# A ViT tower with routed experts: scatters tracked by even and odd pair, two stages written out without loops

### What does this kernel compute?

```python
h = _L0_tok_ref(x, L0_tok_W, L0_tok_b)
h = jnp.concatenate([jnp.broadcast_to(cls_tok, (h.shape[0], 1, h.shape[2])), h], axis=1)
h = h + _L0_attn_ref(_layernorm(h), ...)
h = h + _L0_ffn_ref(_layernorm(h), ...)      # routing and experts
h = h + _L1_attn_ref(_layernorm(h), ...)
h = h + _L1_ffn_ref(_layernorm(h), ...)

def _L0_ffn_ref(x, Wg, bg, W1, b1, W2, b2):
    gate_logits = jnp.einsum('bte,en->btn', x, Wg) + bg
    top = jnp.argmax(gate_logits, axis=-1)
    h = jax.nn.gelu(jnp.einsum('bte,neh->nbth', x, W1) + b1[:, None, None, :], approximate=False)
    y = jnp.einsum('nbth,nhe->nbte', h, W2) + b2[:, None, None, :]
    return jnp.einsum('nbte,btn->bte', y, jax.nn.one_hot(top, 4, dtype=x.dtype))
```

### What was edited?

The one semaphore of the scatters becomes two, one for even and one for odd pairs. GpSimd waits before pair i for the scatters of the pairs of the same parity before it, that is up to i-2. VectorE's two waits on the scatters are rewritten for the two semaphores: pair i-4 before it overwrites a buffer of normalised tokens, pair i-2 before it overwrites a buffer of row numbers. The helper that ran the middle steps in a loop now writes every step out, on all engines of the routing and expert stages, so that every wait there is against a constant; `wait_apart`, where the value is a constant, leaves out its extra semaphore increment.

```diff
-def pipeline(eng, items, depth, lead, step, unroll=UNROLL):
+def pipeline(items, depth, step, unroll):
-    steps = items + depth - 1
-    full = lead + (items - 2 - lead) // unroll * unroll
-    for s in range(lead):
+    for s in range(items + depth - 1):
         step(s, s % unroll)
-    with eng.Fori(lead, full, unroll) as s:
-        for u in range(unroll):
-            step(s + u, u)
-    for s in range(full, steps):
-        step(s, s % unroll)
...
-        picks, onehot_done, rank_ps, ranks, scattered = sem("picks"), sem("onehot_done"), sem("rank_ps"), sem("ranks"), sem("scattered")
+        picks, onehot_done, rank_ps, ranks = sem("picks"), sem("onehot_done"), sem("rank_ps"), sem("ranks")
+        scattered = [sem(f"scattered{u}") for u in range(2)]
...
                     wait_apart(pool, ranks, RANKS * (i + 1), passed_pool)
-                    wait_apart(pool, scattered, 64 * i, passed_pool)
+                    at_least(pool, scattered[i % 2], 64 * (i // 2))
                     for j in range(4):
                         n = P if j % 2 == 0 else T1
                         nc.gpsimd.indirect_dma_start(out=sorted_x, out_offset=bass.IndirectOffsetOnAxis(ap=row_i[p % 2][0:n, j:j + 1], axis=0),
-                                                     in_=xn[p][0:n, j], in_offset=None).then_inc(scattered, 16)
-            pipeline(pool, pairs, DEPTH, ROUTE_LEAD, step, 4)
-            pool.wait_ge(scattered, 64 * pairs)
+                                                     in_=xn[p][0:n, j], in_offset=None).then_inc(scattered[i % 2], 16)
+            pipeline(pairs, DEPTH, step, 4)
+            for u in range(2):
+                pool.wait_ge(scattered[u], 64 * pairs // 2)
...
                     dve.wait_ge(rstd_done, i + 1)
-                    at_least(dve, scattered, 64 * (i - 3))
+                    at_least(dve, scattered[i % 2], 64 * (i // 2 - 1))
...
-                    at_least(dve, scattered, 64 * (i - 1))
+                    at_least(dve, scattered[i % 2], 64 * (i // 2))
...
-            pipeline(pe, pairs, DEPTH, ROUTE_LEAD, step, 4)
+            pipeline(pairs, DEPTH, step, 4)
...
-            pipeline(pe, tiles, 3, E_LEAD, step, 2)
+            pipeline(tiles, 3, step, 2)
```

More of the change, by code:

```diff
@@ L1260, in step @@
                         sp.dma_start(dst, src).then_inc(experts_in, 16)
-            pipeline(sp, pairs, DEPTH, ROUTE_LEAD, step, 4)
+            pipeline(pairs, DEPTH, step, 4)
             sp.wait_ge(experts_in, 16 * len(pieces))
@@ L1319, in step @@
                         nc.scalar.copy(xT[:, c], ps_x[c][0:KC]).then_inc(xt_done, 1)
-            pipeline(act, pairs, DEPTH, ROUTE_LEAD, step, 4)
+            pipeline(pairs, DEPTH, step, 4)
         @block.vector
@@ L1392, in step @@
                     rank(nc.vector.tensor_copy(at, row[:]))
-            pipeline(dve, pairs, DEPTH, ROUTE_LEAD, step, 4)
+            pipeline(pairs, DEPTH, step, 4)
             steps = [1 + EXPERTS]
@@ L1537, in step @@
                         .then_inc(y_out, 16)
-            pipeline(sp, tiles, 3, E_LEAD, step, 2)
+            pipeline(tiles, 3, step, 2)
             sp.wait_ge(y_out, 16 * tiles)
@@ L1560, in step @@
                         nc.scalar.copy(xT[p][:, slot].bitcast(F32R), ps_x[c][:, 0:TS]).then_inc(xt_hi, 1)
-            pipeline(act, tiles, 3, E_LEAD, step, 2)
+            pipeline(tiles, 3, step, 2)
         @block.vector
@@ L1592, in step @@
                     nc.vector.tensor_tensor(y[p][:, 2], ps_y[:, 1, 0:D], b2[p][:], ALU.add).then_inc(y_done, 1)
-            pipeline(dve, tiles, 3, E_LEAD, step, 2)
+            pipeline(tiles, 3, step, 2)
         @block.tensor
```

### What does the profiler show before the change?

The page is one execution under the profiler, slowest core; times in us unless marked ns, Lnnn a source line. Parts: engine busy times, 40 slices in busy tenths (PEclk is TensorE's granted clock), DMA queues, the critical chain, the costliest instruction groups (busy, mean ns, idle before and its releaser), DMA issues. The chain is left out here.

```text
span 3456.2 us, 88077 instructions
## 1 busy us (share of the span) xinstructions
PE 3118.2 (90%) x34928; PEld 2811.9 (81%) x34928; DVE 1778.7 (51%) x4174; ACT 1263.2 (37%) x2046; POOL 1098.1 (32%) x1644
## 2 busy tenths in 40 slices
PE   6999999999999966649999949999999999869999
PEld 6888888888888856649999948888888888669999
DVE  4666666666666646544333424555555555244443
ACT  1333333333333311113333314555555545323333
POOL 3333333333333336650000035454455544100000
PEclk9999999999999955559999979999999999779999
DMA  2122222222222142221211211222222222111111
GB/s 90 68 80 80 71 80 80 71 80 80 71 80 79 51 138 85 81 78 55 59 56 56 60 51 57 63 65 64 64 65 64 65 64 63 31 55 49 49 49 41
DMA packets 188329, 231.93 MB, mean 67 GB/s; under 512 B 42434, under 2 KB 174402, under 8 KB 187970
## 3 DMA queue, kind: packets, MB, share of 16 engines
q1 hardware_dynamic: 171586, 207.29, 18.7%
q0 software_dynamic: 16384, 19.54, 2.0%
HBM read 145.02 MB, written 80.36 MB: 65 GB/s over the span
## 5 line engine op out<-in xcount | busy, mean ns | idle before, releaser
L607 PE MATMUL a_bank<-a_QKT 17*70 17x70 f32 (+3 forms) x12288 | 507.5, 294 | 46.7 <-DVE a_mx L503 23.9
L607 PEld LDWEIGHTS a_bank<-a_QKT 17*70 17x70 f32 (+3 forms) x12288 | 392.4, 163 | 147.2 <-issue 123.1
L706 PE MATMUL a_bank<-a_wqkv,a_xs 128*70 128x288 f32 (+5 forms) x2560 | 428.1, 316 | 0.9 <-DVE a_mx L503 0.5
L304 POOL TENSOR_SCALAR_AFFINE_SELECT a_probs<-a_probs 128x256 f32<-128x256 f32 (+2 forms) x768 | 386.5, 538 | 112.4 <-ACT a_probs L434 83.2
L706 PEld LDWEIGHTS a_bank<-a_wqkv,a_xs 128*128 128x128 f32 (+1 forms) x2560 | 358.6, 172 | 11.5 <-DVE a_xs L479 1.0
L503 DVE TENSOR_REDUCE a_mx<-a_bank 128x8 f32<-128x1584 f32 x128 | 231.4, 1808 | 265.0 <-PE a_bank L607 265.0
L643 PE MATMUL a_bank<-a_w_tok,a_patches 128*128 128x192 f32 x1536 | 309.7, 339 | 18.3 <-DVE a_wqkv L468 16.3
L347 POOL TENSOR_TENSOR a_qkv<-a_rc,a_rs 128x384 f32<-128x384 f32 (+1 forms) x128 | 139.0, 1086 | 515.4 <-DVE a_rs L495 515.4
L643 PEld LDWEIGHTS a_bank<-a_w_tok,a_patches 128*128 128x128 f32 x1536 | 247.8, 193 | 25.5 <-issue 19.4
L434 ACT ACTIVATE a_probs<-a_bank 128x1584 f32<-128x1584 f32 x128 | 190.9, 1492 | 135.5 <-PE a_bank L607 135.5
L542 DVE TENSOR_SCALAR a_xn<-a_h,a_mv,a_rstd 128x192 f32<-128x192 f32 x256 | 201.0, 827 | 75.9 <-POOL a_rstd L339 75.9
(11 more groups left out here) (172 smaller groups left out, 5443.1 us busy)
## 6 DMA issues: line engine op xcount, KB each, us to landing
a_patches<-in_patches SPq DMA_DIRECT2D x64, 768.0 KB, 4.3
h_embed<-a_h SPq DMA_DIRECT2D x64, 192.0 KB, 1.8
a_h_res<-h_embed SPq DMA_DIRECT2D x64, 192.0 KB, 4.4
h_attn<-a_y SPq DMA_DIRECT2D x64, 192.0 KB, 1.9
r_h<-h_attn SPq DMA_DIRECT2D x32, 384.0 KB
a_h_before<-h_attn SPq DMA_DIRECT2D x64, 192.0 KB, 2.4
h_experts<-a_h SPq DMA_DIRECT2D x64, 192.0 KB, 2.7
a_h_res<-h_experts SPq DMA_DIRECT2D x64, 192.0 KB, 2.6
```

The source lines that it names most:

```text
L304: return nc.gpsimd.affine_select(out=probs, in_=probs, compare_op=ALU.is_ge, fill=0.0, base=0, pattern=[[0, n], [1, probs.shape[-1]]], cha ...
L607: return mm(out, QKT[i % 4][lanes, left, l0:l1], QKT[i % 4][lanes, right, r0:r1], tile_position=(32 * j, 0), skip_group_check=True, **flags)
L706: last = mm(bank[0:n, b + j, 0:wide[j]], xs[i % 2][:, x, t * P:t * P + n].bitcast(F32R), wqkv[:, ws, j * wide[0]:j * wide[0] + wide[j]].bi ...
```

### How fast was the old version?

| | before |
|---|---|
| time, median of three | 3456.04 us |
| profiled execution: time, span | 3457.98 us, 3456.2 us |
| mean granted TensorE clock over the span | 0.924 of full speed |
| routing, 1350 to 1400 us: TensorE, VectorE, GpSimd busy | 34.35, 30.54, 34.20 us of 50 |
| the same stretch: granted TensorE clock | 0.50 |
| experts, 1700 to 1800 us: TensorE, VectorE, ScalarE busy | 99.86, 38.03, 37.37 us of 100 |
| the same stretch: granted TensorE clock | 1.00 |
| instruction queue: packets, MB | 263, 4.31 |

### Did it help?

The kernel now needs 1.6% less time.

The kernel takes 3396.64 us (median of four runs, 3392.68 to 3400.34), against 3455.63 us for the kernel before measured beside it: a ratio of 0.9836, with a 95% interval of 0.9814 to 0.9857, or 49 to 64 us less.

A forecast was written before the change was run, and what follows sets the result against it. The prediction took GpSimd to bound the routing stage and counted nine tenths of its 47.2 us wait as saved: 3456 - 43 = 3413 us, between 3390 and 3438 us, with little effect from writing out the loops.

The forecast's parts named there:

- GpSimd limits the routing stage, and its wait goes: Routing stage: GpSimd is the limit; its 1.44 us wait for landed scatters goes, step 8.25 to about 6.8 us.
- VectorE keeps up: Routing stage: VectorE waits for a landing a pair further back; its own work, about 6.3 us, stays under GpSimd's step.
- Nine tenths of the wait, 43 us: Routing stage: of GpSimd's 47.2 us of waiting in 28 places, nine tenths is saved, -43 us.
- The tenth that was taken off: Routing stage: the part of the 47.2 us not counted as saved, expected to turn into waits for ranks.
- The loops matter little: Written-out loops: little effect expected; experts keep TensorE full already, with 1.2 us idle before its 1332 down matmuls.
- The danger named: Expert stage: fetching straight code loses 2.8 us in each of 39 steps, 109 us more, about 3522 us; slower 0.04.

### Why was the prediction right?

The main cause is that GpSimd no longer waits, before it sends a pair of images, for the landing of the pair that it has just sent. With the two semaphores alone, loops kept, the kernel took 3395.33 us; with the loops written out alone it took 3450.11 us, no different from the kernel before beside it (3453.88 us, ratio 1.0002 with an interval of 0.9981 to 1.0023); with both, 3396.64 us.

**GpSimd limits the routing stage, and its wait goes.** Right. The wait of 47.2 us in 28 places is gone and the gap ahead of a pair's first scatter fell from some 1.4 us to 0.20 us. The step, from one pair's first scatter to the next pair's, fell from 8.25 to 6.94 us, where about 6.8 us were forecast. The forecast left no time between the power (the reciprocal root, GpSimd's last instruction ahead of a batch) and the first scatter, and GpSimd takes 0.20 us there even with nothing to wait for. When its addition of 0.24 us was left out as well, the step fell to 6.53 us: GpSimd's own work is now the limit.

**VectorE keeps up.** Right. Its own work was put at 6.3 us a step, under GpSimd's. That figure came from the kernel with loops, where two waits cost VectorE 0.4 us a step each; written out it is at most 5.7 us (a step of 6.94 us holds 1.23 us of waiting for a landing). It waits for landings 23.6 us in 19 places, without delay to GpSimd, whose waits for ranks are one of 4.1 us at the start.

**Nine tenths of the wait, 43 us.** The mechanism is right, and the term was sized too small: the wait was not 47.2 us in 28 places but 57.4 us in 31. The scatters, from the start of the first to the start of the last, take 55.6 us less. Of these the 28 waits give 47.2 - 28 x 0.2 = 41.6 us, nearly what was counted. The tenth that was taken off was to turn into waits for ranks; none came, but 0.2 us stays ahead of each batch, 5.6 us in all, so that the 43 us fit these waits by luck. The rest was not in the sum, because the trace files it under other names. The last three pairs waited 2.83, 2.84 and 4.54 us, listed under VectorE's ranks or under no releaser at all, and now 0.30 us each: 9.3 us. The row numbers of these pairs had been ready for 6.46, 8.16 and 9.85 us, so here too GpSimd waited for the landing of the pair before. A gap of 4.31 us inside one batch gives 4.0 us more. It came back, at 4.33 us, when the one semaphore was put back into written-out code, but its mechanism stays open, and with it whether it must go with a second semaphore. Together 54.9 of the 55.6 us. At the border to the experts 2.7 us are given back, as the writing of zero rows now ends after the scatters, and 52.9 us stay.

**The other 6 us of the 59.** The medians differ by 59 us (49 to 64 us by the interval). In the profiled executions the time ahead of the first scatter and behind the last add, nearly all of it in code that is the same in both kernels, was 9.6 us shorter after. Over five profiled executions of kernels that share this code it varied between 2701.2 and 2724.5 us, so these 6 us cannot be credited to the change; as far as they brought the time below the 3413 us forecast, that was chance.

**The loops matter little.** Right. From first to last scatter the kernel with loops and two semaphores takes 215.9 us, the written-out one 215.2 us. The experts take as long either way: from the first to the last start of the smaller add behind the second matmuls it is 431.8 us before and 431.8 us after. The danger named, that straight code has to be fetched and each step of the experts loses a landing by it, did not come: 20 packets of code more were fetched, and the experts took no longer. The Trainium skill, in "Runtime: NRT & Kernel Launch", section "Instruction fetch mechanics", says that code is streamed ahead in sequence and that a branch to code outside a small window stalls. The trace agrees with the first half, with the 431.8 us of the experts in straight code. Of the second half no run shows anything: with the loops kept the kernel took 3395.33 us, no longer than without.

### What carries over to other kernels?

When an engine issues transfers and waits for each batch before the next, look at which buffer that wait protects; if the waits of the engine that refills the buffers already protect it one batch deeper, the issuer can wait a batch further back. Here that was worth 53 us of the 735 us of routing and experts. Two batches in flight then take a semaphore each, as here. The Trainium skill, "DMA: Bandwidth & Descriptors", section "Why a DMA increments its semaphore by 16 and not by 1", says that increments of a later transfer can fill the count of an earlier one; no run here had two batches in flight on one semaphore. Sum such a wait from every gap ahead of the batch's first instruction, by whatever name the trace files it: at the end of the pipeline here the same landing showed as a wait for another engine, 10.2 us of 57.4 us. When each thing that the batch waits for was ready tells which one held it.

### What did the runs show of the hardware that was not expected?

- Issuing an indirect scatter keeps GpSimd busy: 0.98 to 1.25 us for each scatter of 69 or 128 rows of 768 bytes, and 0.30 us between two. Four of them, with the gaps between, are 5.3 us of the step of 6.94 us. The cost does not grow with the rows: in the kernels before and after, the third scatter of a pair, of 128 rows, took 0.98 to 1.02 us, and the second and fourth, of 69 rows, took 1.15 to 1.25 us.
- In both kernels with a single semaphore GpSimd stood still for 4.31 and 4.33 us ahead of the 63rd scatter, in the middle of a batch where the program has no wait. In the two kernels with two semaphores that compute everything no such gap shows, and with two semaphores and the addition left out there is one of 0.82 us at that scatter, so a single semaphore is not the whole of it. This was not explained.
- In the kernels with the hardware loops two places of VectorE's step cost 0.4 us each (8.4 us in 20 and 8.3 us in 21) that the written-out kernels do not show, and none of it reached the end time.
